# Decoder of two layers: norms inverted once per head and spread by TensorE; other PSUM banks and earlier places for the second cross attention

## The chip, the cores and the metric

One core of one Trainium2 chip runs the whole program in one launch. The metric is the time of one execution on the device in microseconds; the figure for a kernel is the median of its runs.

## The reference

A decoder with two layers works on x of shape 4 x 512 x 128 in float32 (batches B, positions T, model width D) with 16 heads of 8. Each of the six blocks adds to x what it computes from the layer norm of x. Layer 0: causal self attention, cross attention to a context of 77 positions, a mixture of 8 experts (FFN0). Layer 1: a recurrence, cross attention to the same context, a mixture of 8 experts with a shared one (FFN1). The two that the change touches:

```python
# recurrence: r, w, k, v, a, b, g are projections of x mixed with the position before
a = _l2norm(heads(proj(x_a, W_a)))          # t / max(norm over a head's 8 columns, 1e-6)
b = _l2norm(heads(proj(x_b, W_b)))
def step(S, ins):                            # S: 8 x 8 per batch and head, 512 steps
    Sa = jnp.einsum('bhvk,bhk->bhv', S, a_t)
    S = S * jnp.exp(w_t)[:, :, None, :] + Sa[..., None] * b_t[:, :, None, :] + v_t[..., None] * k_t[:, :, None, :]
    o = jnp.einsum('bhvk,bhk->bhv', S, r_t)
# then group norm over each head's 8 columns, times g = sigmoid(...), times W_o

# cross attention: 16 heads, rotary positions on q and k, a mask
scores = jnp.einsum('bqhd,bkhd->bhqk', q, k) / np.sqrt(D) + mask
out = jnp.einsum('bhqk,bhkd->bqhd', softmax(scores), v) @ wo.T + bo
```

## The kernel before

The program is written engine by engine in the order of execution, with semaphores between the engines; nothing reorders it. P = 128 positions of all four batches are a chunk, and NT = 4 chunks make the 512 positions. Columns of a tile of 512 are (batch, position). The first 662 us (layer 0's attention) are not touched. What follows is overlapped by chunk: while VectorE makes the steps of chunk c, TensorE and ScalarE compute FFN0 of the next chunks and the projections of the recurrence of chunk c+1.

The recurrence's projections (`pe_rec`) write seven times 128x512 to three banks of PSUM (`ring`), ScalarE copies five of them to SBUF and squares the two that are to be normalized (a and b). With the matrix `blk_ones` TensorE adds the squares over each head's 8 rows (L885, L888), so that the sum stands in all 8 rows; VectorE takes the maximum (`dve_rec_norms`, L904), ScalarE the root, and VectorE the reciprocal on 128x512 and the product with the bank (`dve_rec_units`, L910 and L915). `sp_rec` sends six tiles to DRAM and fetches them with (batch, head) on the partitions: 6 and 12 DMAs.

`dve_steps(dve, c, t0, t1)` makes positions t0 to t1 of chunk c, two at a time, in four instructions (L1051, L1054, L1056, L1059); `dve_dots` and the outputs' sum (L1096) come in between. GpSimd prepares coefficients for blocks of positions ahead (`pool_pairs_a`, `pool_pairs_b`) and the products of the outputs (`pool_products`, `pool_outputs`).

`out1` takes a finished chunk of outputs: TensorE's mean over a head (`blk_mean`), the deviation (`dve_out1_center`), ScalarE's square, the variance by TensorE, ScalarE's root, and in `dve_out1_norm` the reciprocal on 128x512 (L1142), the product, scale and gate; then Wo and the residual.

The cross attention of layer 1 goes by chunk c and batch b. The context's keys and values are projected once (`pe_ctx1`, `act_ctx1`, `dve_ctx1`). Per chunk: `pe_turn1` transposes the normalized x, `pe_query1` and `dve_query1` make the query with its rotation (L1260, L1270), SyncE spreads it over partitions (`sp_query1`, q_s). Per batch: `pe_scores1` writes four groups of four heads (L1296) to two banks in turn, `dve_masked1` adds the mask to each group (L1359) and takes the maximum; `act_exp1` makes 16 exponentials; `pe_probs1` transposes the 16 heads in four groups of four, all into the one bank `turn_bank` (L1313), and `act_probs1` copies each group out (p_T, L1393), which frees the bank for the next; `pe_weigh1` multiplies by the values (L1327) into `head_bank`, `act_heads1` copies (o_T, L1401), `pe_back1` transposes back (L1334) into the same `head_bank`, `dve_finish1` divides by the sum (L1372, L1374). `pe_project1` and `dve_residual1` (L1379) end a chunk. For batches 0 and 1, `pe_scores1` of batch b+2 stands between the weighing and the way back.

VectorE's order is a table by hand: slices of `dve_steps` with the FFN0's additions, norms, masks and finishes between them. Chunk 3's steps carry the cross attention of chunks 0 to 2 between them; that of chunk 3 and FFN1 (up, down and route of 8 experts, from 1598 us on) come after all steps.

## Time and profile before

| | us |
|---|---|
| median of 3 runs | 1769.18 |
| lowest and highest | 1768.32, 1782.63 |
| the profiled execution | 1780.55 |
| its span | 1778.8 |
| TensorE busy | 1381.2 (78%) |
| VectorE busy | 1078.1 (61%) |
| ScalarE busy | 633.9 (36%) |
| GpSimd busy | 445.2 (25%) |

The profiled execution is one of the same program, with its own time; the durations in the rows are its own. In the rows PE is TensorE, PEld its weight loads, DVE VectorE, ACT ScalarE, POOL GpSimd, SP SyncE. An entry in brackets at the end of a row is the idle time ahead of that instruction and what released it. The share of busy time is a mean over stages that have different limits, so the stages are read apart.

### The profile page before, as it was taken

Reading aid. Unit: us, or ns where it says so; the run is one execution under the profiler, and the core shown is the slowest. Engines: PE = TensorE matmul, PEld = TensorE weight load, DVE = VectorE, ACT = ScalarE, POOL = GpSimd, SP = SyncE. Lnnn points to the kernel's source line nnn. Section 1 sums busy time; section 2 is a strip of 40 time slices with the busy share of each in tenths; the row PEclk is TensorE's granted clock in tenths of the full one; section 3 lists DMA queues with packets and bytes.
Section 4 is the critical chain, followed back from the end, with each engine's and each line's share of the span. In section 5 each row is a group of like instructions: output and inputs, shape, how many; then the busy total and the mean of one; then the engine's idle time right before and its main releaser. Section 6 shows DMA issues by size and latency. Waiting matters only on the chain.

```text
span 1778.8 us, 23025 instructions
## 1 busy us (share of the span) xinstructions
PE 1381.2 (78%) x7876; PEld 747.9 (42%) x7876; DVE 1078.1 (61%) x3048; ACT 633.9 (36%) x1329; POOL 445.2 (25%) x854
## 2 busy tenths in 40 slices
PE   5999999999999979973278439345677774778887
PEld 2444444444434326543046227214456562553332
DVE  5666666555555302329979979997757653315553
ACT  0455655555455523430132123012324241332222
POOL 2223220000000000015546545554523311002222
PEclk7899999999898969996679659665555555555555
DMA  3000000000000101260151051141100000000000
GB/s 89 14 15 14 2 15 15 2 15 1 15 1 1 49 13 48 65 142 12 36 113 60 24 101 55 36 83 27 53 7 1 7 13 0 7 1 1 1 0 24
DMA packets 63284, 52.35 MB, mean 29 GB/s; under 512 B 6256, under 2 KB 51088, under 8 KB 63008
## 3 DMA queue, kind: packets, MB, share of 16 engines
q1 hardware_dynamic: 54856, 35.80, 8.7%
q10 hardware_dynamic: 8312, 15.09, 2.8%
q8 instruction: 63, 1.03, 0.2%
q14 instruction: 53, 0.43, 0.1%
HBM read 36.65 MB, written 8.39 MB: 25 GB/s over the span
## 4 chain that ended last, share of the span: by engine, by line
PE 28%; DVE 25%; issue 4%; ACT 4%; DMA 1%; SPq 1%; POOL 1%; ACTq 0%; POOLq 0%; DVEq 0%
DVE terms L1051 4%; DVE terms L1056 4%; PE st_bank L1313 4%; DVE hist L1059 3%; PE st_bank L1476 3%; DVE sums L1054 3%; PE st_bank L1296 2%; PE st_bank L775 2%; PE pv_bank L1296 2%; ACT p_T L1393 2%; PE st_bank L765 2%; DVE x_sb L831 1%; PE pv_bank L765 1%; PE st_bank L1327 1%; PE st_bank L1447 1%
## 5 line engine op out<-in xcount | busy, mean ns | idle before, releaser
L465 PE MATMUL st_bank<-q_t,k_t 32*128 32x512 f32 (+4 forms) x1152 | 358.9, 584 | 7.0 <-ACT probs L633 5.8
L633 ACT ACTIVATE probs<-st_bank 128x512 f32<-128x512 f32 (+3 forms) x576 | 273.6, 526 | 230.3 <-PE st_bank L465 227.0
L465 PEld LDWEIGHTS st_bank<-q_t,k_t 32*128 32x128 f32 (+1 forms) x1152 | 122.3, 184 | 183.8 <-ACT probs L633 122.4
L445 PE MATMUL smax_bank<-k_t,q_t 32*128 32x512 f32 (+3 forms) x490 | 181.3, 576 | 6.3 <-DMA k_t<-qk_f 5.6
L658 POOL TENSOR_SCALAR sdev<-meanvar 128x4 f32<-128x4 f32 x24 | 5.7, 236 | 584.5 <-DVE meanvar L535 584.5
L445 PE MATMUL mix_bank<-k_t,q_t 32*128 32x512 f32 (+3 forms) x270 | 142.8, 610 | 0.2 <-DVE turn_a L557 0.2
L485 PE MATMUL pv_bank<-probs,v_aug 128*32 128x512 f32 (+4 forms) x1152 | 138.2, 552 | 2.6 <-ACT heads_T L645 1.8
L445 PE MATMUL st_bank<-k_t,q_t 32*128 32x512 f32 (+3 forms) x264 | 136.5, 598 | 0.0
L775 PEld LDWEIGHTS st_bank<-down,hidden 128*128 128x128 f32 x1024 | 122.2, 196 | 29.6 <-DVE x_sb L831 17.6
L775 PE MATMUL st_bank<-down,hidden 128*128 128x128 f32 x1024 | 122.5, 279 | 15.1 <-DVE x_sb L831 15.1
L575 DVE TENSOR_REDUCE mx<-smax_bank 128x1 f32<-128x512 f32 x127 | 84.0, 685 | 49.4 <-PE mix_bank L445 24.5
L1051 DVE TENSOR_TENSOR terms<-hist,by_state 128x96 f32<-128x96 f32 x255 | 107.0, 420 | 6.7 <-DVE hist L1059 0.5
L1313 PE MATMUL st_bank<-ident,p 128*77 128x128 f32 x256 | 70.3, 428 | 45.7 <-ACT p_T L1393 45.7
L1059 DVE TENSOR_REDUCE hist<-terms 128x32 f32<-128x128 f32 x256 | 95.4, 373 | 8.8
L683 POOL TENSOR_SCALAR_AFFINE_SELECT probs<-probs 128x256 f32<-128x256 f32 x128 | 52.5, 411 | 158.1 <-ACT probs L633 158.1
L1056 DVE TENSOR_TENSOR terms<-sums,rows_kb 128x64 f32<-128x64 f32 x256 | 86.7, 339 | 8.7
L1385 ACT ACTIVATE p<-p,neg 128x77 f32<-128x77 f32 x256 | 65.5, 346 | 63.3 <-DVE neg L1364 63.3
L855 ACT ACTIVATE hidden<-st_bank 128x512 f32<-128x512 f32 x64 | 38.2, 597 | 136.0 <-PE st_bank L765 136.0
L1393 ACT ACTIVATE p_T<-st_bank 77x512 f32<-77x512 f32 x64 | 37.9, 593 | 126.0 <-PE st_bank L1313 126.0
L1296 PE MATMUL st_bank<-k_s,q_s 32*128 32x77 f32 x256 | 63.5, 423 | 24.8 <-DMA q_s<-turn_a 15.0
L765 PE MATMUL st_bank<-x_T,up 128*128 128x512 f32 x128 | 74.7, 668 | 6.6 <-ACT hidden L855 6.5
L1313 PEld LDWEIGHTS st_bank<-ident,p 128*77 128x77 f32 x256 | 50.2, 242 | 64.0 <-issue 63.5
(341 smaller groups left out, 2762.2 us busy)
## 6 DMA issues: line engine op xcount, KB each, us to landing
seqs<-scr_seq SPq DMA_DIRECT2D x40, 256.0 KB, 7.1
up<-in_up ACTq DMA_DIRECT2D x28, 256.0 KB, 2.9
down<-in_down ACTq DMA_DIRECT2D x28, 256.0 KB, 3.2
scr_seq<-dense SPq DMA_DIRECT2D x24, 256.0 KB, 2.3
q_t<-qk_f SPq DMA_DIRECT2D x32, 64.0 KB, 2.1
k_t<-qk_f SPq DMA_DIRECT2D x16, 73.6 KB, 2.2
x_sb<-in_x SPq DMA_DIRECT2D x4, 256.0 KB, 2.7
rope<-in_rope SPq DMA_DIRECT2D x1, 1024.0 KB, 6.0
```

The lines of the kernel that those rows point to most:

```text
L445: m = pe.matmul(to[:, 0:w], q_t[at, g, qt * P:(qt + 1) * P], k_t[at, g, 0:w], start=True, stop=True)
L465: pe.matmul(score_banks[u % 3][0:kn, 0:T - q0], k_t[at, g, k0:k0 + kn], q_t[at, g, q0:T], start=True, stop=True).then_inc(a.st, 1)
L485: m = pe.matmul(pv_bank[32 * j:32 * j + 32, q0:T], v_aug[0:kn, kt, 4 * g + j, :], probs[0:kn, (2 * v + j // 2) % NPR, j % 2, 0:T - q0], st ...
L575: dve.tensor_reduce(mx[:, G % 2, qt, j:j + 1], src, AX.X, ALU.max).then_inc(a.mx_done, 1)
L633: act.activation(probs[0:kn, q % NPR, k, 0:T - q0], score_banks[u % 3][0:kn, 0:T - q0], ACT.Exp).then_inc(a.ex, 1)
L765: pe.matmul(up_bank[k % 2], up0[:, g % WS, n * P:(n + 1) * P], x0_T[:, :], start=True, stop=True).then_inc(f.up, 1)
L775: m = pe.matmul(y_bank[g % 2][:, b * P:(b + 1) * P], hidden[:, g % 2, n, b * P:(b + 1) * P], down0[:, g % WS, n, :], start=(n == 0), stop= ...
L1051: dve.tensor_tensor(terms[:, buf, s, 0:3, :, :], prev.unsqueeze(1).to_broadcast([P, 3, I, DH]), by_state[:, buf, :, :, s].unsqueeze(2).to_ ...
L1056: dve.tensor_tensor(terms[:, buf, s, 3:5, :, :], sums[:, buf, s, :, :].unsqueeze(3).to_broadcast([P, 2, I, DH]), rows_kb[:, buf, 1:3, :, s ...
L1059: dve.tensor_reduce(hist[:, buf, s, :, :], terms[:, buf, s, 2:6, :, :].rearrange("p x i k -> p i k x"), AX.X, ALU.add).then_inc(r.step, 1)
L1296: m = pe.matmul(score_bank[n % 2][:, g * SC:(g + 1) * SC], q1_s[at, g, b * P:(b + 1) * P], k1_s[at, g, b, :], start=True, stop=True)
L1313: m = pe.transpose(turn_bank[0:SC, j * P:(j + 1) * P], p1[:, b % 2, 4 * g + j, :], ident[:, :])
```

## The change

It has three parts.

1. Norms on one row per head. `pick_row(n)` is a matrix that adds the 8 rows of each head and puts the 16 sums on rows 16n to 16n+15. Eight matmuls of 128 columns accumulate the sums for both tiles and all four batches in one 128x128 tile. The maximum, the root and the reciprocal (`dve_rec_inverse`, two positions after the maximum) work on 128x128. `pick_out` spreads the inverses back: eight matmuls of 128 columns into `mix` and `ring[0]`. The product then takes a copy in SBUF (two more copies by ScalarE, `r.raw`) and the spread inverse in PSUM. The group norm of the recurrence's output does the same with four matmuls each way (parts "var" and "spread").
2. Banks of the cross attention. Scores turn over three banks and not two, the transposed probabilities over two and not one, and the way back has a bank of its own (`back_bank`). The waits follow (`slot_bank`, `slot_free`).
3. Places. The context's projections move from behind the norms of chunk 3 to ahead of its projections on TensorE, and on VectorE from step 84 of chunk 2 to step 68; the first query from step 102 to 84; masks, finishes and the output of chunk 2 move by some 4 to 14 positions; `dve_finish1(2, 2)` stands before the last steps. GpSimd's clearing of the buffers and norms go to earlier blocks. SyncE's order is the same. In both kernels the twelve loads of chunk 3's recurrence stand ahead of k_s on SyncE's queue.

The diff, cut to its core; of VectorE's hand-written table two stretches are shown:

```diff
+        def pick_row(n):
+            return pick_in[:, P - H - H * n:2 * P - H - H * n]
...
         def pe_rec(pe, c):
...
-            pe.wait_ge(r.sq, per(c, 2, 1))
-            pe.matmul(mix, blk_ones[:, :], sq[:, 0, :], start=True, stop=True).then_inc(r.n2, 1)
+            for k in range(2):
+                pe.wait_ge(r.sq, per(c, 2, k + 1))
+                for b in range(B):
+                    m = pe.matmul(mix[:, 0:P], pick_row(4 * k + b), sq[:, k, b * P:(b + 1) * P], start=(k + b == 0), stop=(k + b == B))
+            m.then_inc(r.n2, 1)
+            pe.wait_ge(r.inv, c + 1)
             pe.wait_ge(r.kept, per(c, 5, 5))
-            pe.wait_ge(r.sq, per(c, 2, 2))
-            pe.matmul(ring[0], blk_ones[:, :], sq[:, 1, :], start=True, stop=True).then_inc(r.n2, 1)
+            for k, to in enumerate((mix, ring[0])):
+                for b in range(B):
+                    m = pe.matmul(to[:, b * P:(b + 1) * P], pick_out[:, 4 * k + b, :], nrm[:, :], start=True, stop=True)
+                m.then_inc(r.spread, 1)
...
         def dve_rec_norms(dve, c):
 
-            for k in range(2):
-                dve.wait_ge(r.n2, per(c, 2, k + 1))
-                dve.tensor_scalar(nrm[:, k, :], (mix, ring[0])[k], NORM_EPS ** 2, None, ALU.max).then_inc(r.n2f, 1)
+            dve.wait_ge(r.n2, c + 1)
+            dve.tensor_scalar(nrm[:, :], mix[:, 0:P], NORM_EPS ** 2, None, ALU.max).then_inc(r.n2f, 1)
+
+        def dve_rec_inverse(dve, c):
+            dve.wait_ge(r.n2s, c + 1)
+            dve.reciprocal(nrm[:, :], nrm_sd[:, :]).then_inc(r.inv, 1)
 
         def dve_rec_units(dve, c):
 
-            for k in range(2):
-                dve.wait_ge(r.n2s, per(c, 2, k + 1))
-                dve.reciprocal(nrm[:, k, :], sq[:, k, :]).then_inc(r.inv, 1)
-            if c:
-                dve.wait_ge(r.scr, per(c - 1, 96, 96))
-            for k in range(2):
-                dve.wait_ge(r.inv, per(c, 2, k + 1))
-                dve.tensor_tensor(dense[:, A_ + k, :], ring[(A_ + k) % 3], nrm[:, k, :], ALU.mult).then_inc(r.unit, 1)
+            for k, by in enumerate((mix, ring[0])):
+                dve.wait_ge(r.raw, per(c, 2, k + 1))
+                dve.wait_ge(r.spread, per(c, 2, k + 1))
+                dve.tensor_tensor(dense[:, A_ + k, :], dense[:, A_ + k, :], by, ALU.mult).then_inc(r.unit, 1)
...
+            for k in range(2):
+                act.activation(dense[:, A_ + k, :], ring[(A_ + k) % 3], ACT.Copy).then_inc(r.raw, 1)
...
-            for k in range(2):
-                act.wait_ge(r.n2f, per(c, 2, k + 1))
-                act.activation(sq[:, k, :], nrm[:, k, :], ACT.Sqrt).then_inc(r.n2s, 1)
+            act.wait_ge(r.n2f, c + 1)
+            act.activation(nrm_sd[:, :], nrm[:, :], ACT.Sqrt).then_inc(r.n2s, 1)
...
+        def out1_bank(c, part):
+            return ring[("mean", "var", "wo").index(part) if c < 2 else 0]
...
             elif part == "var":
                 pe.wait_ge(r.osq, c + 1)
-                pe.matmul(ring[1], blk_mean[:, :], o_sq[:, :], start=True, stop=True).then_inc(r.var, 1)
+                to = out1_bank(c, part)
+                for b in range(B):
+                    m = pe.matmul(to[:, 0:P], pick_row(b), o_sq[:, b * P:(b + 1) * P], start=(b == 0), stop=(b == B - 1))
+                m.then_inc(r.var, 1)
+            elif part == "spread":
+                pe.wait_ge(r.oinv, c + 1)
+                to = out1_bank(c, "var")
+                for b in range(B):
+                    m = pe.matmul(to[:, b * P:(b + 1) * P], pick_out[:, b, :], o_inv[:, :], start=True, stop=True)
+                m.then_inc(r.ospread, 1)
...
+        def dve_out1_inverse(dve, c):
+
+            dve.wait_ge(r.sd, c + 1)
+            dve.reciprocal(o_inv[:, :], o_sd[:, :]).then_inc(r.oinv, 1)
 
         def dve_out1_norm(dve, c):
 
-            dve.wait_ge(r.sd, c + 1)
-            dve.reciprocal(o_sq[:, :], o_sd[:, :]).then_inc(r.oinv, 1)
-            dve.wait_ge(r.oinv, c + 1)
-            dve.tensor_tensor(o_n[:, :], o_cen[:, :], o_sq[:, :], ALU.mult).then_inc(r.on, 1)
+            dve.wait_ge(r.ospread, c + 1)
+            dve.tensor_tensor(o_n[:, :], o_cen[:, :], out1_bank(c, "var"), ALU.mult).then_inc(r.on, 1)
...
+        score_bank = up_bank + [ring[2]]
+        turn_bank = [y_bank[0], mix]
+        head_bank, back_bank = y_bank[1], ring[1]
...
+        def slot_bank(c, i):
+            return score_bank[(SLOTS * c + i) % 3]
+
+        def slot_free(pe, c, i):
+
+            if i >= 5:
+                pe.wait_ge(z.masked, per(c, NPC, i - 4))
+            elif i >= 3:
+                pe.wait_ge(z.turned, per(c, 2, i - 2))
+            elif c:
+                pe.wait_ge(z.masked, per(c - 1, NPC, NPC - 2 + i))
+            elif i < 2:
+                pe.wait_ge((z.ctxTs, z.ckt)[i], 1)
+            else:
+                pe.wait_ge(r.unit, 2 * NT)
...
         def pe_query1(pe, c):
...
-                if c:
-                    pe.wait_ge(z.masked, NPC * c - 1 + n)
-                else:
-                    pe.wait_ge((z.ctxTs, z.ckt)[n], 1)
-                pe.matmul(score_bank[n], w1x[:, n, :], xT[:, :], start=True, stop=True).then_inc(z.proj, 1)
+                slot_free(pe, c, n)
+                pe.matmul(slot_bank(c, n), w1x[:, n, :], xT[:, :], start=True, stop=True).then_inc(z.proj, 1)
 
...
             for g in range(4):
                 pe.wait_ge(z.ex, per(n, H, 4 * (g + 1)))
-                if 4 * n + g:
-                    pe.wait_ge(z.pT, 4 * n + g)
+                if 4 * n + g >= 2:
+                    pe.wait_ge(z.pT, 4 * n + g - 1)
                 for j in range(4):
-                    m = pe.transpose(turn_bank[0:SC, j * P:(j + 1) * P], p1[:, b % 2, 4 * g + j, :], ident[:, :])
+                    m = pe.transpose(turn_bank[g % 2][0:SC, j * P:(j + 1) * P], p1[:, b % 2, 4 * g + j, :], ident[:, :])
                 m.then_inc(z.ptr, 1)
 
...
         def pe_back1(pe, c, b):
-            pe.wait_ge(z.o1, B * c + b + 1)
+            n = B * c + b
+            pe.wait_ge(z.o1, n + 1)
+            if b:
+                pe.wait_ge(z.hd, n)
+            elif c:
+                pe.wait_ge(z.hT, c)
+            else:
+                pe.wait_ge(r.unit, 2 * NT)
             for g in range(4):
-                m = pe.transpose(head_bank[:, g * P:(g + 1) * P], o1_T[:, g, :], ident[:, :])
+                m = pe.transpose(back_bank[:, g * P:(g + 1) * P], o1_T[:, g, :], ident[:, :])
             m.then_inc(z.o1t, 1)
 
         def pe_project1(pe, c):
             pe.wait_ge(z.hd, per(c, B, B))
-            pe.wait_ge(z.pT, per(c, 4 * B, 4 * B))
             for b in range(B):
-                m = pe.transpose(turn_bank[:, b * P:(b + 1) * P], heads1[:, b, :], ident[:, :])
+                m = pe.transpose(back_bank[:, b * P:(b + 1) * P], heads1[:, b, :], ident[:, :])
             m.then_inc(z.hdt, 1)
...
                             pe_up0(pe, c + 1, e + 2)
                 if c in (1, 2):
-                    for part in ("mean", "var", "wo"):
+                    for part in ("mean", "var", "spread", "wo"):
                         pe_out1(pe, c - 1, part)
...
                     pe_rec_turn(pe, c + 1)
+                    if c == 2:
+                        pe_ctx1(pe)
                     pe_rec(pe, c + 1)
                 if c + 2 < NT:
...
-            pe_ctx1(pe)
             pe_turn1(pe, 0)
             pe_query1(pe, 0)
...
@@ -1939,9 +2001,18 @@
                 dve_rec_mix(dve, c + 1, range(4))
                 dve_steps(dve, c, 58, 64)
                 dve_rec_mix(dve, c + 1, range(4, 7))
-                dve_steps(dve, c, 64, 72)
+                if not second:
+                    dve_norm_stats(dve, 0, z, chunk(0))
+                dve_steps(dve, c, 64, 68)
+                if not second:
+                    dve_ctx1(dve)
+                dve_steps(dve, c, 68, 72)
                 dve_rec_norms(dve, c + 1)
-                dve_steps(dve, c, 72, 80)
+                if not second:
+                    dve_norm_apply(dve, 0, z, chunk(0))
+                dve_steps(dve, c, 72, 74)
+                dve_rec_inverse(dve, c + 1)
+                dve_steps(dve, c, 74, 80)
                 dve_rec_units(dve, c + 1)
...
             dve_steps(dve, 2, 80, 84)
-            dve_ctx1(dve)
-            dve_steps(dve, 2, 84, 86)
-            dve_norm_stats(dve, 0, z, chunk(0))
-            dve_steps(dve, 2, 86, 92)
-            dve_norm_apply(dve, 0, z, chunk(0))
-            dve_steps(dve, 2, 92, 102)
             dve_query1(dve, 0)
...
```

TensorE at the norms of chunk 3's recurrence, before (mix_bank and smax_bank are the banks `mix` and `ring[0]`; L1195 and L1199 belong to `pe_ctx1`):

```order
L883 MATMUL smax_bank<-xi,w1a 128x512
L885 MATMUL mix_bank<-sq,blk_ones 128x512
L888 MATMUL smax_bank<-sq,blk_ones 128x512
L1195 MATMUL st_bank<-ident,ctx 128x77 x4
L1199 MATMUL pv_bank<-ctx_T,w1x 128x308
L1199 MATMUL st_bank<-ctx_T,w1x 128x308
```

and after (L719 is `pe_turn1`, L1310 the first query; `pe_ctx1` has gone ahead of the seven projections):

```order
L891 MATMUL smax_bank<-xi,w1a 128x512
L895 MATMUL mix_bank<-sq,pick_in 128x128 x8
L901 MATMUL mix_bank<-nrm,pick_out 128x128 x4
L901 MATMUL smax_bank<-nrm,pick_out 128x128 x4
L719 MATMUL st_bank<-ident,xn 128x128 x4
L1310 MATMUL st_bank<-xT,w1x 128x512
L1310 MATMUL pv_bank<-xT,w1x 128x512
```

The two sums of 512 columns have become eight matmuls of 128 and eight more behind VectorE's reciprocal, and the first query follows them at once.

TensorE in a round of the cross attention, chunk 0, from the way back of batch 0 to that of batch 1, before (L1334 way back, L1313 transposes, L1327 weighing, L1296 scores):

```order
L1334 MATMUL st_bank<-ident,o_T 128x128 x4
L1313 MATMUL st_bank<-ident,p 77x128 x16
L1327 MATMUL st_bank<-p_T,v_aug 32x128 x16
L1296 MATMUL st_bank<-k_s,q_s 128x77 x4
L1296 MATMUL pv_bank<-k_s,q_s 128x77 x4
L1296 MATMUL st_bank<-k_s,q_s 128x77 x4
L1296 MATMUL pv_bank<-k_s,q_s 128x77 x4
L1334 MATMUL st_bank<-ident,o_T 128x128 x4
```

and after, from the same place (L1388 way back, L1360 transposes, L1374 weighing, L1341 scores):

```order
L1388 MATMUL smax_bank<-ident,o_T 128x128 x4
L1360 MATMUL st_bank<-ident,p 77x128 x4
L1360 MATMUL mix_bank<-ident,p 77x128 x4
L1360 MATMUL st_bank<-ident,p 77x128 x4
L1360 MATMUL mix_bank<-ident,p 77x128 x4
L1374 MATMUL st_bank<-p_T,v_aug 32x128 x16
L1341 MATMUL st_bank<-k_s,q_s 128x77 x8
L1341 MATMUL pv_bank<-k_s,q_s 128x77 x4
L1341 MATMUL st_bank<-k_s,q_s 128x77 x4
L1388 MATMUL smax_bank<-ident,o_T 128x128 x4
```

The sixteen transposes into one bank are four groups that turn over `st_bank` and `mix_bank`; the scores run over three banks (two of them tiles named st_bank), and the way back writes to smax_bank.

VectorE between steps 74 and 80 of chunk 2, before (L1051 to L1059 are the steps, L1096 the outputs' sum):

```order
L1096 TENSOR_REDUCE o_seq<-o_prod 128x16x4
L1051 TENSOR_TENSOR terms<-hist,by_state 128x96
L1054 TENSOR_REDUCE sums<-terms 128x8
L1056 TENSOR_TENSOR terms<-sums,rows_kb 128x64
L1059 TENSOR_REDUCE hist<-terms 128x32
L910 RECIPROCAL nrm<-sq 128x512 x2
L915 TENSOR_TENSOR dense<-smax_bank,nrm 128x512
L915 TENSOR_TENSOR dense<-st_bank,nrm 128x512
```

and after, the inverse's place and the units' (L1065 to L1073 are the steps, L1027 the dots):

```order
L1070 TENSOR_TENSOR terms<-sums,rows_kb 128x64
L1073 TENSOR_REDUCE hist<-terms 128x32
L1027 TENSOR_REDUCE dots<-dot_prod 128x32
L921 RECIPROCAL nrm<-nrm_sd 128x128
L1065 TENSOR_TENSOR terms<-hist,by_state 128x96
L1068 TENSOR_REDUCE sums<-terms 128x8
```

```order
L1065 TENSOR_TENSOR terms<-hist,by_state 128x96
L1068 TENSOR_REDUCE sums<-terms 128x8
L1070 TENSOR_TENSOR terms<-sums,rows_kb 128x64
L1073 TENSOR_REDUCE hist<-terms 128x32
L928 TENSOR_TENSOR dense<-dense,mix_bank 128x512
L928 TENSOR_TENSOR dense<-dense,smax_bank 128x512
```

Two reciprocals of 512 columns side by side have become one of 128, six positions ahead of the products.

## Rows read from the trace of the kernel before

**Rows 1.** Windows: busy us of PE, PEld, DVE, ACT, POOL; granted clock; DMA share; GB/s.

```profile
800.00:1185.00 385.00, 211.85 (x914) 134.63 (x914) 347.40 (x968) 81.73 (x125) 213.79 (x424) 0.73 0.22 53
1185.00:1456.00 271.00, 179.09 (x1036) 139.91 (x1036) 195.38 (x527) 86.24 (x253) 92.25 (x196) 0.53 0.12 25
1437.10:1446.40 9.30, 9.30 (x73) 8.32 (x72) 4.28 (x9) 5.07 (x18) 0.00 (x0) 0.50 0.01 2
1477.40:1525.20 47.80, 18.99 (x44) 9.73 (x44) 20.37 (x63) 7.14 (x9) 5.81 (x7) 0.50 0.02 6
1525.20:1598.00 72.80, 57.55 (x357) 47.08 (x358) 16.01 (x32) 28.19 (x85) 0.00 (x0) 0.50 0.00 1
```

**Rows 2.** Lines by form, VectorE, 800 to 1186: busy, mean ns | idle before.

```profile
L910 DVE RECIPROCAL nrm<-sq 128x512 f32<-128x512 f32 x6 | 19.7, 3318 | 0.0
...
L1142 DVE RECIPROCAL o_sq<-o_sd 128x512 f32<-128x512 f32 x2 | 6.7, 3342 | 0.0
...
L904 DVE TENSOR_SCALAR nrm<-mix_bank 128x512 f32<-128x512 f32 x3 | 2.0, 681 | 0.0
```

**Rows 3.** Lines by form, VectorE, 1185.1 to 1477.4.

```profile
L1372 DVE RECIPROCAL rden<-st_bank 128x16 f32<-128x16 f32 x12 | 3.0, 250 | 12.4 <-PE st_bank L1334 12.4
```

**Rows 4.** Timeline, VectorE, 755 to 775: start, length, instruction, idle before it.

```profile
759.09 0.69 DVE L904 TENSOR_SCALAR nrm<-mix_bank 128x512 f32<-128x512 f32 x1 [3.03 <-PE mix_bank L885]
...
767.83 0.68 DVE L915 TENSOR_TENSOR dense<-st_bank,nrm 128x512 f32<-128x512 f32 x1
```

**Rows 5.** Timeline, all engines, 874 to 884.

```profile
875.62 0.85 DVE L1051 TENSOR_TENSOR terms<-hist,by_state 128x96 f32<-128x96 f32 x1
...
878.17 0.32 DVE L1051 TENSOR_TENSOR terms<-hist,by_state 128x96 f32<-128x96 f32 x1
...
882.05 0.85 POOL L1074 TENSOR_TENSOR o_prod<-hist,seqs 128x256 f32<-128x256 f32 x1
```

**Rows 6.** VectorE's waits, 1185.1 to 1456.6: us in total, times, longest.

```profile
DVE p L1359 <- PE st_bank L1296: 32.4, 21, 3.5
DVE turn_a L1270 <- PE st_bank L1260: 12.1, 2, 8.9
DVE p L1359 <- PE pv_bank L1296: 9.1, 21, 0.5
DVE x_sb L1379 <- PE st_bank L1346: 5.7, 2, 3.1
```

**Rows 7.** Timeline, TensorE, 1437 to 1453.

```profile
1438.99 1.34 PE L1296 MATMUL st_bank<-k_s,q_s 32*128 32x77 f32 x5
...
1444.47 1.11 PE L1334 MATMUL st_bank<-ident,o_T 128*128 128x128 f32 x4
...
1449.43 1.10 PE L1313 MATMUL st_bank<-ident,p 128*77 128x128 f32 x4 [0.78 <-ACT p_T L1393]
1451.31 1.10 PE L1313 MATMUL st_bank<-ident,p 128*77 128x128 f32 x4 [0.78 <-ACT p_T L1393]
```

**Rows 8.** Timeline, ScalarE, 1437 to 1453.

```profile
1437.72 4.09 ACT L1385 ACTIVATE p<-p,neg 128x77 f32<-128x77 f32 x16
...
1448.70 0.59 ACT L1393 ACTIVATE p_T<-st_bank 77x512 f32<-77x512 f32 x1 [1.29 <-PE st_bank L1313]
```

**Rows 9.** Timeline, SyncE's queue, 1160 to 1220.

```profile
1199.18 2.99 SPq L1235 DMA_DIRECT2D k_s<-k_full  x4
1210.91 2.38 SPq L1280 DMA_DIRECT2D q_s<-turn_a  x4
```

**Rows 10.** Timeline, VectorE, 1456 to 1478.

```profile
1456.00 0.69 DVE L1096 TENSOR_REDUCE o_seq<-o_prod 128x64 f32<-128x512 f32 x1 [1.92 <-POOL o_prod L1080]
...
1469.27 0.29 DVE L1374 TENSOR_TENSOR heads<-st_bank,rden 128x128 f32<-128x128 f32 x1
1477.31 0.69 DVE L1379 TENSOR_TENSOR x_sb<-x_sb,st_bank 128x512 f32<-128x512 f32 x1 [7.75 <-PE st_bank L1346]
```

**Rows 11.** Timeline, TensorE, 865 to 902.

```profile
899.28 1.15 PE L747 MATMUL mix_bank<-ident,xn 128*128 128x128 f32 x4 [31.73 <-DVE xn L783]
```

236 lines of the change are left out of this document (127 added, 109 removed).

## The prediction

> **What bounds the kernel now.** I read the windows view first, by stage of the second half; nothing of the first 662 us is touched but one load. From 800 to 1185 us VectorE is busy 347.40 of 385 us and TensorE 211.85: the recurrence's steps on VectorE set the time, so a VectorE instruction taken out there is worth its length. From 1185 to 1456 no engine is full (VectorE 195.38 and TensorE 179.09 of 271), and TensorE's clock is down to 0.53. From 1477 on, TensorE stands at 0.50, the lower of its two levels (1.2 GHz); it is busy 57.55 of 72.80 us in the last chunk's cross attention [rows 1]. Then VectorE's waits for 1185.1 to 1456.6: 63.1 us in all, of which the four largest are 59.3. 41.5 of them are masks waiting for scores (32.4 and 9.1), 12.1 the query's turn, 5.7 the residual [rows 6]. Last the timelines of TensorE and ScalarE for one round: four transposes (1.1 us) start every 1.88 us, because each group waits 0.78 us for the copy p_T of the one before. The turned probabilities have a single bank [rows 7]. So VectorE waits for TensorE, and TensorE, four times a batch, for ScalarE's copy.
>
> **The change, part by part.** The sum is made against the profiled execution, 1780.55 us (span 1778.8), which is 0.64% above the median of the runs, 1769.18; the difference is carried over to the median.
>
> A, start of the recurrence. Before, the first maximum begins at 759.09 and the second unit ends at 767.83 + 0.68 = 768.5 [rows 4]. Two reciprocals of 512 columns, 3.32 each [rows 2], stand between. After: one maximum that has to wait for both sums of squares (0.95 later, 760.04), about 0.3; a root of 128 columns, 0.35 by my estimate (a copy of 512 takes ScalarE 0.59 [rows 8]); one reciprocal of 128; four matmuls of 128 columns for the first bank, 0.6 to 1.1; the products, 1.3; and four hand-overs of 0.2. The reciprocal of 128 columns is in no row: 16 columns take 0.25 [rows 3], 512 take 3.32 [rows 2]; these are its bounds, and the line between them gives 0.94, which I take. The end comes at 760.04+0.3+0.35+0.94+0.9+1.3+0.8 = 764.6 to 764.9. **-3.8.**
>
> B, instructions gone from VectorE's full stretch. Norms of chunks 1 to 3: six reciprocals, 19.7 [rows 2], become three of 0.94: -16.9. Six maxima of 0.68 become three of about 0.3 (between 0.25 and 0.68): -3.2. Three of group norm's reciprocals, 3.34 each [rows 2], become 0.94: -7.2. The products stay at 512 columns and still read PSUM. **-27.3**; with the reciprocal at 0.25 it is -31.4, and at 3.3 -13.
>
> C, cover that goes. GpSimd prepares the next pair beneath those reciprocals; the outputs' product at 882.05, say, lies beneath one. When it runs beside steps instead, a step's product takes 0.85 where it takes 0.32 alone [rows 5]. With 1.5 for each pair of reciprocals, 1 for each single one, and 1 or 2 for the context's projections, which now stand ahead of step 80 (TensorE and VectorE have gaps there, and their instructions are the same): **+7**. Bounds: nothing, and all the work hidden, 5.0 beneath a pair and 3.3 beneath a single one, 3 x 5.0 + 3 x 3.3 = 24.9.
>
> D, VectorE's waits from step 80 of chunk 2 to the last step of chunk 3. Three things act. The turned probabilities get a second bank: groups of transposes need no longer wait for p_T, 1.88 becomes 1.04, 3.3 a batch. Scores get a third bank: 1438.99 to 1444.47 is 5.48 for a batch [rows 7], with pauses at each change of bank; I take 4.65. The way back has its own bank. A round of one batch is about 1.9 for the weighing, 5.5 for scores, 0.9 for the way back and 6.7 to 7 for transposes, 15.0 in all; it falls to 1.9 + 4.65 + 0.9 + 4.2 = 11.65. Then the places: context and first query come 18 steps earlier, so the chain of the first scores begins at step 84. This chain is SP's: before, k_s is issued at 1199.18, behind the twelve loads of the recurrence's own stage, and q_s at 1210.91 [rows 9]. I walked both orders forward with 1.6 to 1.7 us for a pair of positions (1.2 alone and up to 2 beside GpSimd) and a round of 11.65. The waits I find: masks 12 (6 for the very first, since the twelve loads still stand ahead of k_s on SP's queue and scores can't start before about 21 us behind step 80; 3 for the first of chunk 1; three of 1), queries 4, residuals 9 (5 of them the recurrence's, for its Wo), outputs 2, others 1: 28. 63.1 - 28 = **-35**. Bounds: 45 and 15 left.
>
> E, the tail of chunk 2. From the last outputs, 1456.69, to the residual at 1477.31 are 20.6 us, with two batches still to finish; the last heads are written at 1469.27, and the projection takes 8.0 from there [rows 10]. After, batch 2 finishes before the last steps and only batch 3 is left: 0.6 plus the 8.0. **-12.**
>
> F, the recurrence's output of chunk 3, 1477.4 to 1525.2, is a chain with nothing beside it (TensorE busy 18.99 of 47.80 [rows 1]). The reciprocal gives -2.4, the root on 128 columns -0.35; the spread adds four matmuls (1.1, as four of 128 columns take in [rows 7]), two hand-overs and the start of TensorE, 2.1. **-0.7.**
>
> G, cross attention of chunk 3, 72.8 us with TensorE busy 57.55 at 0.50 [rows 1]. Four batches of transposes, 3.3 each for the first three and 2.7 for the last, where o_T waits behind ScalarE's exponentials of 4.09 [rows 8]; and three batches' scores ahead of their transposes, 0.8 each. **-15.**
>
> H, FFN1: nothing changes, **0**. The same for the first 755 us.
>
> Sum: -3.8 -27.3 +7 -35 -12 -0.7 -15 = -86.8. 1780.55 - 86.8 = 1693.8 for an execution like the profiled one, and 1769.18 - 86.8 = 1682.4 for the median. I forecast 1682.
>
> What could hide in it: TensorE is now held, in order, at the wait for the inverse (step 74 instead of the norms' sums alone), and the transposes of the FFN's input stand behind it. Before, TensorE is idle 31.73 us before those transposes at 899.28 [rows 11], since VectorE's normalized input comes late; the hold ends long before. So I cost it at nothing; if that cover went, each microsecond of it would be one of FFN0.
>
> **Rivals.**
> (a) The waits come back elsewhere. With TensorE and VectorE nearly balanced (a round of 11.65 against some 5 pairs of steps plus the masks), any place put too early waits. For it: the places were moved 10 to 18 steps forward while SP's twelve loads were not, and the query's buffers are only free when SP has sent them. Against: masks' waits now are mostly of the transposes' making. 45 us of waits instead of 28, and 5 more in E: 1682 + 17 + 5 = 1704. Chance 0.20.
> (b) The change does not do what it says: a second bank gives no overlap, since ScalarE's p_T (0.59), with hand-overs of 0.7 around it, still paces the groups. For it: ScalarE waits 1.29 us for each group [rows 8] and TensorE 0.78 [rows 7]. Against: two banks share one such loop of 1.88, which makes 0.94 a group, under the 1.04 of TensorE. D would be -10, E -5, G -4: 1682 + 25 + 7 + 11 = 1725. Chance 0.08.
> (c) TensorE gets its upper level in the cross attention, because its gaps are gone. Then ScalarE sets the round: 4.09 + 5 copies of 0.59 + 0.5 = 7.5 [rows 8] instead of 11.65, four times in chunk 3 (-16), -8 in D and -4 in F and E: 1654. Against: from 1437.10 to 1446.40 TensorE is busy 9.30 of 9.30 us and its clock stays at 0.50 [rows 1]. Chance 0.10. The Trainium skill ("TensorE: Matmul & The Clock Gate", section "Part 4: PE-mode transpose") says that transposes don't count as busy time for the clock; by this the rows' 0.50 would stay, and the trace agrees as far as that gapless stretch goes.
> (d) GpSimd's hidden work comes back in full: a VectorE product with both inputs in SBUF is held for as long as GpSimd's instruction lasts, and the other way round. All 24.9 us of C appear instead of 7: 1682 + 18 = 1700. For it: the product at 875.62 takes 0.85, about as long as GpSimd's instruction beside it. Against: only two of a step's four instructions have two SBUF inputs. Chance 0.05. The Trainium skill ("SBUF — State Buffer", section "Who interferes with whom") states the exclusive lock for two inputs in SBUF; the row agrees in kind.
> (e) The slower side: the hold of TensorE at the inverse. If TensorE then stays at the lower level through all of FFN0, its 211.85 us at 0.73 become 211.85 x 0.73 / 0.50 = 309, +97, and 1682 + 97 = 1779, slower than before; it decides once more than some 87 of these 97 us are not hidden. Against: in 800 to 1185 TensorE has 173 us of idle time that would take most of it, and the 31.73 us of idle time at 899 are there already [rows 11]. Chance 0.03.
>
> **How the numbers follow.** 0.54 for the forecast, 0.20 (a), 0.08 (b), 0.10 (c), 0.05 (d), 0.03 (e). The forecast's own spread is the reciprocal's and the waits' bounds: from -4 to +14 and from -13 to +17. The range is 1655 to 1712: it takes in (c) at its edge, (a) and (d), and leaves out (b), (e) and half of (c)'s lower side, some 0.15. Within 1% is about what a measurement of this kernel can tell from no change, here 1751.5 to 1786.9. Only (e), and what lies beyond (b), reach it: faster 0.95, within 1% 0.03, slower 0.02.
>
> **What would show it right or wrong.** The changed kernel's lines view should have three reciprocals of 128x128 of 0.94 in 800 to 1185 (0.25 or 3.3: B is off). Its timeline of one round should show groups of transposes 1.04 apart, without a wait for p_T; if 1.88 stays, (b). VectorE's waits from step 80 on should sum to 28; if the masks keep 30 or more, (a), and the first place to look is the first mask behind q_s. The last outputs should lie some 9 us before the residual of chunk 2. A mean of the step's first product well above that of before speaks for (d). The granted clock should be 0.50 from the last chunk on; more is (c). An idle time of TensorE ahead of the FFN's transposes that ends with the inverse and not with the input would show (e). The forecast is wrong if the sum of D, E and G is under 45 or over 80.

## The result, and the profile after

The changed kernel takes 1682.6 us (median of 10 runs, 1674.23 to 1692.82), the one before 1773.34 (10 runs, 1768.14 to 1785.72): ratio 0.9478, 95% interval 0.9443 to 0.9514, 86 to 99 us less. The forecast was 1682. That the total fits so well is in part luck. The forecast took 86.8 us off a median of 1769.18; in these runs the median of before is 1773.34, and the change is 90.7. And the errors of the terms cancel, as the stages show: the last chunk, the start of the recurrence and two stages that were costed at nothing fell by more than forecast, the stretch with VectorE's waits by 6 us less.

I cut both profiled executions at the same events on VectorE: the first statistics of FFN0, the end of the units of chunk 0, the first step, the end of chunk 3's units (step 80 of chunk 2), the last outputs, the residual of chunk 2, the recurrence's residual of chunk 3, the residual of chunk 3, the end. Lengths in us, of the profiled executions (ends minus ends, from the timelines):

| stage | before | after | difference | terms of the forecast |
|---|---|---|---|---|
| layer 0's attention (not touched) | 659.3 | 651.3 | -8.0 | 0 |
| start of FFN0 to units of chunk 0 | 109.2 | 103.4 | -5.8 | A: -3.8 |
| to the first step | 31.2 | 28.2 | -3.0 | 0 |
| steps to the units of chunk 3 | 386.6 | 374.4 | -12.2 | B and C: -24.9 + 5.5, and some 6 of the context moved in: -13 |
| to the last outputs | 270.3 | 234.7 | -35.6 | D: -35, B -2.4, C +1.5, and some 6 of the context moved out: -42 |
| to residual 2 | 21.3 | 9.0 | -12.3 | E: -12 |
| to the recurrence's residual 3 | 32.9 | 32.3 | -0.6 | F: -0.7 |
| to residual 3 | 87.9 | 68.8 | -19.1 | G: -15 |
| FFN1 | 180.0 | 178.1 | -1.9 | H: 0 |

The first row is not the change's. Over the fourteen profiled executions of this study that stretch takes from 646 to 670 us with the same code; from 300 to 646 us TensorE's granted clock is 0.91 in the longest of them and 0.96 or 0.97 in those of 646 to 652 us. As far as these executions tell, this is what spreads the runs of one kernel. So the stages are compared apart, and a ratio of whole runs is good to some 0.7% here. The stages scatter too. In the nine kernels that share the changed kernel's norms and places, the steps up to the units of chunk 3 take 372.7 to 376.1 us; FFN1 without fillers takes 178.1 to 181.3. There is one profiled execution of each kernel, so a difference of 2 or 3 us in a long stage is not told from nothing.

VectorE's lines between the first step and step 80 of chunk 2 (busy us, mean ns | idle before), answering to [rows 2, 3]:

```profile
L1065 DVE TENSOR_TENSOR terms<-hist,by_state 128x96 f32<-128x96 f32 x168 | 73.9, 440 | 4.3
...
L1070 DVE TENSOR_TENSOR terms<-sums,rows_kb 128x64 f32<-128x64 f32 x168 | 60.7, 361 | 5.7
...
L921 DVE RECIPROCAL nrm<-nrm_sd 128x128 f32<-128x128 f32 x3 | 2.8, 943 | 0.0
...
L1171 DVE RECIPROCAL o_inv<-o_sd 128x128 f32<-128x128 f32 x2 | 1.8, 918 | 0.0
...
L917 DVE TENSOR_SCALAR nrm<-mix_bank 128x128 f32<-128x128 f32 x3 | 0.8, 281 | 0.0
```

The reciprocal of 128 columns takes 0.94 as the line between 0.25 and 3.3 had it, and the maximum 0.28. The chain at the start on VectorE's timeline, to be read against [rows 4]:

```profile
749.75 0.29 DVE L917 TENSOR_SCALAR nrm<-mix_bank 128x128 f32<-128x128 f32 x1 [3.96 <-PE mix_bank L895]
...
753.99 0.69 DVE L928 TENSOR_TENSOR dense<-dense,smax_bank 128x512 f32<-128x512 f32 x1 [0.20 <-PE smax_bank L901]
```

From the maximum to the end of the second unit are 4.93 us (753.99 + 0.69 - 749.75) where 9.42 were. VectorE's waits between step 80 and the last outputs, which answer to [rows 6]:

```profile
DVE p L1414 <- PE st_bank L1341: 17.0, 13, 6.7
DVE x_sb L1434 <- PE st_bank L1400: 6.1, 2, 3.2
DVE p L1414 <- PE pv_bank L1341: 5.3, 6, 1.3
DVE x_sb L1184 <- PE smax_bank L1161: 4.6, 1, 4.6
```

With 1.9 for the outputs 34.9 us instead of 63.1; the forecast had 28. The query's waits are gone altogether (4 were left in the forecast), the masks keep 22.3 (12). One wait of 6.7 for the first mask is the one I named (6): it stands behind SyncE's twelve loads. The rest is mostly a pattern I had not seen: 1.2 to 1.3 us for the fourth group in eight of the twelve batches:

```profile
1180.99 0.48 DVE L1414 TENSOR_TENSOR p<-st_bank,mask1c 128x308 f32<-128x308 f32 x1 [6.74 <-PE st_bank L1341]
...
1196.29 0.48 DVE L1414 TENSOR_TENSOR p<-st_bank,mask1c 128x308 f32<-128x308 f32 x1 [1.31 <-PE st_bank L1341]
```

TensorE's waits in the same stretch show where it comes from:

```profile
PE st_bank L1341 <- DVE p L1414: 20.6, 5, 7.8
...
PE pv_bank L1341 <- DVE p L1414: 9.5, 3, 3.8
```

TensorE has written three groups into the three banks and stands still until VectorE's first mask of the batch frees one, 30.1 us in eight batches, seven of which are among the eight above; the fourth group's scores begin only then, and VectorE, three masks later, waits for them. So in most batches of this stretch it is VectorE that sets the pace now.

The round itself, TensorE in the last chunk, against [rows 7]:

```profile
1460.98 1.18 PE L1374 MATMUL st_bank<-p_T,v_aug 77*32 77x128 f32 x32
...
1462.70 0.27 PE L1341 MATMUL pv_bank<-k_s,q_s 32*128 32x77 f32 x1
...
1467.11 1.06 PE L1360 MATMUL st_bank<-ident,p 128*77 128x128 f32 x4
1467.96 1.06 PE L1360 MATMUL mix_bank<-ident,p 128*77 128x128 f32 x4
1469.00 1.10 PE L1360 MATMUL st_bank<-ident,p 128*77 128x128 f32 x4
1469.90 1.06 PE L1360 MATMUL mix_bank<-ident,p 128*77 128x128 f32 x4
1470.89 1.18 PE L1374 MATMUL st_bank<-p_T,v_aug 77*32 77x128 f32 x32
```

The transposes run without a wait here, 0.85 to 1.04 apart, as the forecast said (one group of the batch before still waited 0.42). The weighing takes 1.18 where it took 1.94 and a score 0.27 where it took 0.41. From one weighing to the next are 9.91 us (1470.89 - 1460.98), where the forecast had 11.65. Windows of 1 us, with the granted clock ahead of the DMA's share:

```profile
1459.00:1460.00 1.00, 0.60 (x3) 0.64 (x4) 0.22 (x2) 0.73 (x2) 0.00 (x0) 0.50 0.00 0
1460.00:1461.00 1.00, 1.00 (x11) 0.84 (x9) 0.00 (x0) 0.46 (x1) 0.00 (x0) 0.70 0.00 0
1461.00:1462.00 1.00, 1.00 (x33) 0.72 (x32) 0.00 (x0) 1.00 (x4) 0.00 (x0) 1.00 0.00 0
1463.00:1464.00 1.00, 1.00 (x18) 1.00 (x16) 0.70 (x2) 1.00 (x5) 0.00 (x0) 1.00 0.00 0
1464.00:1465.00 1.00, 1.00 (x8) 1.00 (x8) 0.70 (x2) 1.00 (x5) 0.00 (x0) 0.51 0.00 0
...
1470.00:1471.00 1.00, 1.00 (x9) 0.69 (x11) 0.00 (x0) 0.59 (x2) 0.00 (x0) 0.58 0.00 0
1471.00:1472.00 1.00, 1.00 (x33) 0.64 (x32) 0.00 (x0) 1.00 (x4) 0.00 (x0) 1.00 0.00 0
```

The clock goes to its upper level behind the four groups of transposes and falls back before the scores are done, in both rounds of this stretch. By stage, to be read against [rows 1] (steps, stretch, last chunk, FFN1):

```profile
782.90:1157.30 374.40, 233.70 (x1034) 157.76 (x1034) 337.65 (x983) 83.68 (x132) 213.02 (x416) 0.74 0.23 55
1157.30:1392.00 234.70, 154.53 (x1102) 126.55 (x1100) 187.07 (x510) 88.78 (x261) 96.40 (x207) 0.62 0.14 29
...
1433.40:1502.10 68.70, 51.46 (x366) 41.38 (x366) 20.88 (x48) 29.81 (x87) 1.27 (x2) 0.60 0.02 5
1502.10:1680.00 177.90, 150.83 (x480) 59.63 (x478) 85.41 (x253) 50.27 (x90) 40.65 (x38) 0.54 0.02 6
```

Between step 80 and the last outputs the granted clock is 0.62 and in the last chunk 0.60, where 0.53 and 0.50 stood.

### The profile page after: what moved, and what is told of

The parts are those of the page before. It is cut to its first block, busy times and chain, and to the rows that moved or that the text cites. A ratio compares the mean times of both kernels' runs of the same rounds, so it can differ in the third digit from the quotient of the medians.

```text
span 1680.2 us, 23374 instructions
## 1 busy us (share of the span) xinstructions
PE 1349.8 (80%) x8044; PEld 745.5 (44%) x8044; DVE 1049.6 (62%) x3040; ACT 631.7 (38%) x1333; POOL 447.8 (27%) x854
## 4 chain that ended last, share of the span: by engine, by line
DVE 29%; PE 22%; issue 3%; ACT 2%; SPq 2%; DMA 2%; POOL 1%; ACTq 0%; POOLq 0%; DVEq 0%
DVE terms L1065 5%; DVE terms L1070 5%; DVE hist L1073 4%; DVE sums L1068 3%; PE st_bank L1531 3%; PE st_bank L779 2%; PE st_bank L1341 2%; PE st_bank L769 2%; DVE x_sb L835 1%; PE pv_bank L769 1%; SPq L982 1%; PE st_bank L1502 1%; PE smax_bank L1519 1%; DVE o_seq L1110 1%; DVE mx L1417 1%
## 5 line engine op out<-in xcount | busy, mean ns | idle before, releaser
L469 PE MATMUL st_bank<-q_t,k_t 32*128 32x512 f32 (+4 forms) x1152 | 352.3, 571 | 7.0 <-ACT probs L637 5.8
L1065 DVE TENSOR_TENSOR terms<-hist,by_state 128x96 f32<-128x96 f32 x255 | 108.1, 424 | 6.4
L1073 DVE TENSOR_REDUCE hist<-terms 128x32 f32<-128x128 f32 x256 | 95.6, 373 | 8.8
L1341 PE MATMUL st_bank<-k_s,q_s 32*128 32x77 f32 x352 | 58.7, 365 | 44.7 <-DMA q_s<-turn_a 24.2
L1341 PEld LDWEIGHTS st_bank<-k_s,q_s 32*128 32x128 f32 x352 | 54.3, 268 | 50.3 <-DMA q_s<-turn_a 27.3
L835 DVE SCALAR_TENSOR_TENSOR x_sb<-st_bank,gates,x_sb 128x128 f32<-128x128 f32 x128 | 35.9, 343 | 60.9 <-PE st_bank L779 60.9
L769 PE MATMUL pv_bank<-x_T,up 128*128 128x512 f32 x128 | 70.3, 633 | 0.0
```

Source lines behind the costliest of these rows:

```text
L469: pe.matmul(score_banks[u % 3][0:kn, 0:T - q0], k_t[at, g, k0:k0 + kn], q_t[at, g, q0:T], start=True, stop=True).then_inc(a.st, 1)
L769: pe.matmul(up_bank[k % 2], up0[:, g % WS, n * P:(n + 1) * P], x0_T[:, :], start=True, stop=True).then_inc(f.up, 1)
L1065: dve.tensor_tensor(terms[:, buf, s, 0:3, :, :], prev.unsqueeze(1).to_broadcast([P, 3, I, DH]), by_state[:, buf, :, :, s].unsqueeze(2).to_ ...
L1073: dve.tensor_reduce(hist[:, buf, s, :, :], terms[:, buf, s, 2:6, :, :].rearrange("p x i k -> p i k x"), AX.X, ALU.add).then_inc(r.step, 1)
L1341: m = pe.matmul(slot_bank(c, i)[:, g * SC:(g + 1) * SC], q1_s[at, g, b * P:(b + 1) * P], k1_s[at, g, b, :], start=True, stop=True)
```

## The experiments

Unless said otherwise, each is compared with the kernel before by the ratio of its runs, and by the stages of its own profiled execution. A ratio is to runs of the kernel before that were made beside it (medians 1769.19 to 1782.98), so it need not be the quotient of the medians in the table. "Stretch" is from the units of chunk 3 to the last outputs, "last chunk" from the recurrence's last residual to that of chunk 3, "tail" from the last outputs to residual 2, "steps" from the first step to the units of chunk 3.

| kernel | median | ratio, interval | steps | stretch | tail | last chunk | waits of VectorE in the stretch |
|---|---|---|---|---|---|---|---|
| before | 1773.34 | | 386.6 | 270.3 | 21.3 | 87.9 | 63.1 |
| changed | 1682.60 | 0.9478 (0.9443 to 0.9514) | 374.4 | 234.7 | 9.0 | 68.8 | 34.9 |
| norms only | 1742.36 | 0.9818 (0.9759 to 0.9876) | 367.2 | 271.0 | 21.0 | 87.6 | 64.3 |
| places only | 1767.86 | 0.9974 (0.9936 to 1.0013) | 392.6 | 269.3 | 10.4 | 87.8 | 66.3 |
| banks and places | 1726.45 | 0.9705 (0.9635 to 0.9775) | 393.8 | 236.3 | 9.0 | 69.2 | 34.4 |
| norms and banks | 1695.67 | 0.9549 (0.9471 to 0.9626) | 367.6 | 241.5 | 13.3 | 68.8 | 36.7 |
| one turn bank | 1723.32 | 0.9684 (0.9603 to 0.9765) | 376.1 | 255.4 | 10.5 | 85.0 | 54.7 |
| two score banks | 1701.03 | 0.9579 (0.9496 to 0.9662) | 373.1 | 243.4 | 9.0 | 69.4 | 42.9 |
| way back in the head bank | 1691.05 | 0.9537 (0.9472 to 0.9603) | 374.5 | 236.7 | 9.0 | 68.9 | 36.0 |
| one turn bank, gaps filled | 1699.06 | 0.9544 (0.9462 to 0.9625) | 375.0 | 236.4 | 8.2 | 77.8 | 36.5 |
| k_s and q_s first | 1682.39 | 0.9496 (0.9423 to 0.9568) | 373.7 | 226.9 | 9.0 | 69.2 | 27.2 |
| tune 1 | 1678.33 | 0.9410 (0.9326 to 0.9495) | 373.9 | 226.5 | 9.0 | 70.0 | 26.7 |
| tune 2 | 1662.60 | 0.9388 (0.9310 to 0.9466) | 374.4 | 214.5 | 9.0 | 68.7 | 14.2 |
| tune 2, FFN1's gap filled | 1658.32 | 0.9355 (0.9278 to 0.9431) | 372.7 | 216.5 | 9.0 | 69.1 | 15.9 |

**The three parts apart.** Norms only: the functions of part 1 with the banks and orders of before. Against the kernel before, VectorE's order changes by the inverse's place alone; against the changed kernel, the banks are those of before:

```diff
                 dve_rec_norms(dve, c + 1)
-                dve_steps(dve, c, 72, 80)
+                dve_steps(dve, c, 72, 74)
+                dve_rec_inverse(dve, c + 1)
+                dve_steps(dve, c, 74, 80)
```

```diff
-        score_bank = up_bank + [ring[2]]
-        turn_bank = [y_bank[0], mix]
-        head_bank, back_bank = y_bank[1], ring[1]
+        score_bank = up_bank
+        turn_bank, head_bank = y_bank
```

> The kernel before with part 1 alone (norms and group norm inverted on 128 columns and spread by TensorE; banks and places as before). My theory: parts A, B, C and F of the sum, without the context's move: -4 -27 +6 -1, about -26, so some 1747 beside 1773, ratio 0.985. From the first step to the end of chunk 3's units VectorE should be busy some 19 us less than before. Rival: the reciprocals covered GpSimd's work (24.9 us) and all of it comes back: -4 at most, ratio 0.998. Rival: a part of the 27 us is lost in waits for TensorE, since three of the seven are in the stretch where VectorE waits anyway: -20.

It came out at -27 by the medians and at -1.8%, some 32 us, by the ratio. The steps' stage is 19.4 us shorter, which is B's 24.9 less 5.5 of C. Most of the 5.5 can be read from the steps' products: 168 of each, at 430 and 350 ns before.

```profile
L1065 DVE TENSOR_TENSOR terms<-hist,by_state 128x96 f32<-128x96 f32 x168 | 74.3, 443 | 4.4
...
L1070 DVE TENSOR_TENSOR terms<-sums,rows_kb 128x64 f32<-128x64 f32 x168 | 61.5, 366 | 5.7
```

443 and 366 ns now: 168 x (13 + 16) = 4.9 us. Another 1.0 is in the gate's product on 128x512 behind the group norm (692 ns before, 1193 now, twice). So some 6 us come back of the 21.6 that were hidden in this stage (3 x 5.0 + 2 x 3.3), and the rival by which all of it comes back falls. The single reciprocal of the group norm in the stretch saves nothing (270.3 and 271.0): VectorE waits there anyway, as the second rival said of that part. It is 2.4 us of 27.

Banks and places: the changed kernel with the functions of the norms of before.

```diff
-            for k, by in enumerate((mix, ring[0])):
-                dve.wait_ge(r.raw, per(c, 2, k + 1))
-                dve.wait_ge(r.spread, per(c, 2, k + 1))
-                dve.tensor_tensor(dense[:, A_ + k, :], dense[:, A_ + k, :], by, ALU.mult).then_inc(r.unit, 1)
+            for k in range(2):
+                dve.wait_ge(r.n2s, per(c, 2, k + 1))
+                dve.reciprocal(nrm[:, k, :], sq[:, k, :]).then_inc(r.inv, 1)
...
```

> The changed kernel with the norms of before (blk_ones, reciprocals of 512 columns); banks and places of the change stay. If the parts add up: 1682.6 + 26 = 1709, ratio to before 0.963. If the banks and places need the early spread (or the early release by the units) to pay, it is above 1720.

Its median is 1726, above the 1709 expected and above 1720, and by the total that would be the second case. The ratio's interval (0.9635 to 0.9775) is wide, though, and the profiled execution had 670.3 us in layer 0's attention, 19 more than the changed kernel's. Behind layer 0 it is 32.6 us longer than the changed kernel, where 26 were expected: 19.4 in the steps (393.8), 5.9 up to the units of chunk 0, 1.6 ahead of the first step, 0.6 at the recurrence's last residual, and 1.6 in the stretch, 0.4 in the last chunk and 3.2 in FFN1, these three within the scatter or close to it. So the parts add up by stages to 7 us, and no stage shows that the banks need the new norms.

Norms and banks: the changed kernel with the orders of before on all engines.

```diff
+            pe_ctx1(pe)
             pe_turn1(pe, 0)
...
             dve_steps(dve, 2, 80, 84)
+            dve_ctx1(dve)
+            dve_steps(dve, 2, 84, 86)
+            dve_norm_stats(dve, 0, z, chunk(0))
+            dve_steps(dve, 2, 86, 92)
+            dve_norm_apply(dve, 0, z, chunk(0))
+            dve_steps(dve, 2, 92, 102)
             dve_query1(dve, 0)
...
```

> The changed kernel with the hand-written orders of before (places of context, query, masks, finishes), new norms and new banks. My theory: the banks shorten TensorE's round (15.0 to 11.65), which pays in the last chunk (-15 to -19) whatever the places, and in the steps' stretch only as far as VectorE waited for the round: waits 63 before, 40 here. Two batches are left after the last outputs: 17 instead of 20.6 there. -26 -17 -20 -3 = -66, 1707, ratio 0.963. Rival: the places alone made the gain of the steps' stretch, the banks only that of the last chunk: -26 -17 = 1730, ratio 0.976.

Places only: the orders of the change with norms and banks of before.

> The kernel before with the orders of the change alone: context at step 68, query at 84, masks and finishes earlier; norms and banks as before. My theory: with a round of 15.0 TensorE can't follow the earlier masks, so most of the earlier places turn into waits; -5 to -15, 1758 to 1768. If the places were the main cause of the gain after step 80, it is -40, 1733.

These two show where D came from. Norms and banks is at 1696 where 1707 was expected, and the rival by which the places alone made the gain of the stretch falls: it is 241.5 with the places of before. Steps and stretch together take 609.1 us with norms and banks (367.6 + 241.5), and 609.1 with the places as well (374.4 + 234.7): the new places gain nothing there that can be told, they move 7 us from one side of step 80 to the other. They gain 4.3 us in the tail (13.3 and 9.0). Alone, on the kernel before, they cost 5 us in these two stages (392.6 + 269.3 = 661.9 beside 656.9) and gain 10.9 in the tail; by the ratio no difference can be told. That is less than the 5 to 15 us expected of them. The first query at step 84 and the masks 10 positions earlier turned into waits: those for masks are 42.8 us, beside 41.5. So what the stretch gained is the banks', as far as these stages can tell.

Not all of the 7 us is the context's work. Part 3 also moved GpSimd's clearing of the buffers, and in the changed kernel it lies beside a normalization of VectorE:

```profile
1110.82 5.39 DVE L545 TENSOR_SCALAR xn<-x_sb,meanvar,rstd 128x128 f32<-128x128 f32 x4
...
1111.21 1.12 POOL L1219 MEMSET k_s<- 128x1232 f32 x1
1112.27 1.80 POOL L1220 MEMSET q_s<- 128x2048 f32 x1
1114.01 1.80 POOL L1221 MEMSET v_aug<- 77x2048 f32 x1
```

With norms and banks alone, where the clearing is elsewhere, the same four instructions take 1.10 us:

```profile
1128.81 1.10 DVE L545 TENSOR_SCALAR xn<-x_sb,meanvar,rstd 128x128 f32<-128x128 f32 x4
```

VectorE goes on when the third of GpSimd's clearings has ended, 4.3 us late. Banks and places has the same 4.3 us. The clearing at another block was not tried; if it cost nothing there, the places would be worth these 4.3 us in the steps.

**The banks apart.**

```diff
-        turn_bank = [y_bank[0], mix]
+        turn_bank = [y_bank[0], y_bank[0]]
...
-                if 4 * n + g >= 2:
-                    pe.wait_ge(z.pT, 4 * n + g - 1)
+                if 4 * n + g:
+                    pe.wait_ge(z.pT, 4 * n + g)
```

> The changed kernel with both turns of the transposed probabilities in one bank. My theory: groups of transposes start 1.88 us apart again and not 1.0, 3.3 us a batch: +13 in the last chunk, and +10 to +20 in the steps' stretch, where VectorE would wait longer for masks; 1683 + 28 = 1711. Rival (the copy paces the groups with two banks as well): no difference, 1683.

```diff
-        score_bank = up_bank + [ring[2]]
+        score_bank = up_bank
...
-            if i >= 5:
-                pe.wait_ge(z.masked, per(c, NPC, i - 4))
+            if i >= 4:
+                pe.wait_ge(z.masked, per(c, NPC, i - 3))
```

> The changed kernel with two banks for scores and not three. My theory: 0.8 us a batch that TensorE waits for masks, +3 in the last chunk and about as much before: 1688. Rival: the third bank hides nothing, since VectorE comes late to the masks anyway and TensorE then waits for it in order: more than +10, as TensorE can no longer run a batch of scores ahead.

```diff
-        head_bank, back_bank = y_bank[1], ring[1]
+        head_bank, back_bank = y_bank[1], y_bank[1]
...
             if b:
-                pe.wait_ge(z.o1, n)
+                pe.wait_ge(z.hd, n)
```

> The changed kernel with the way back in the bank of the weighed heads, as before the change, so that weighing batch b+1 waits for VectorE's finish of batch b. My theory: costs little in the last chunk (VectorE is free there), and a few us in the steps' stretch where a finish stands behind steps: +3 to +10. Rival: nothing.

Without the second turn bank the stretch is 20.7 us longer, the last chunk 16.2 and the tail 1.5: 38, where I had expected 28. The third score bank is worth 8.7 in the stretch and 0.6 in the last chunk; my theory of 0.8 a batch everywhere was wrong, since in the last chunk VectorE is free for the mask at once. That TensorE may run ahead of VectorE's steps, as the rival had it, fits both figures, at a little less than its 10 us. The way back's own bank gives 2.0 and 0.1, which is within the scatter of the stages.

The groups of transposes, with one turn bank:

```profile
1485.50 1.11 PE L1360 MATMUL st_bank<-ident,p 128*77 128x128 f32 x4 [1.27 <-ACT p_T L1448]
...
1489.26 1.11 PE L1360 MATMUL st_bank<-ident,p 128*77 128x128 f32 x4 [0.77 <-ACT p_T L1448]
1490.30 1.94 PE L1374 MATMUL st_bank<-p_T,v_aug 77*32 77x128 f32 x32
...
1493.39 0.42 PE L1341 MATMUL st_bank<-k_s,q_s 32*128 32x77 f32 x1
```

They read as before the change: 1.88 apart, 0.77 of wait, weighing 1.94, a score 0.42. But 3.3 us a batch make 13 in the last chunk and not 16, and the difference between this row's weighing and the changed kernel's (1.94 and 1.18) can't come from a bank. In the windows of the profiled executions the clock of the last chunk falls into two groups: 0.60 to 0.62 in all nine kernels with two turn banks, 0.50 to 0.52 in before, norms only, places only and one turn bank.

**What raises the clock.** The next experiment keeps the single bank and its wait, and gives TensorE something to do meanwhile:

```diff
                 m.then_inc(z.ptr, 1)
+                if g < 3:
+                    for j in range(3):
+                        pe.transpose(mix[:, j * P:(j + 1) * P], ident[:, :], ident[:, :])
```

> one_turn with three transposes of the identity into the bank left free between the groups of the transposed probabilities; they have no use, and the output is as before. It asks what raised TensorE's clock to 0.60 in the last chunk's cross attention of the kernels with two such banks. If it is that TensorE has no gaps between the transposes, the clock rises here too (0.58 or more in the last chunk), and a round gets shorter than one_turn's 15 us, about 13.5: -5 in the last chunk. If it is not, the clock stays at 0.50 to 0.52 and the last chunk takes 85 us or more.

```profile
1478.89 0.85 PE L1364 MATMUL mix_bank<-ident 128*128 128x128 f32 x3
1479.88 1.11 PE L1360 MATMUL st_bank<-ident,p 128*77 128x128 f32 x4
...
1481.76 0.77 PE L1360 MATMUL st_bank<-ident,p 128*77 128x128 f32 x4
1482.46 1.18 PE L1377 MATMUL st_bank<-p_T,v_aug 77*32 77x128 f32 x32
...
1484.25 0.27 PE L1341 MATMUL st_bank<-k_s,q_s 32*128 32x77 f32 x1
```

```profile
1175.00:1411.40 236.40, 164.21 (x1210) 132.64 (x1208) 187.13 (x511) 88.95 (x261) 95.53 (x207) 0.68 0.13 29
1452.00:1529.80 77.80, 57.57 (x402) 45.10 (x402) 20.99 (x48) 29.96 (x87) 1.26 (x2) 0.63 0.02 4
```

In the first fence the fillers (L1364) stand between the groups, the weighing takes 1.18 and a score 0.27. In the second are the stretch and the last chunk: the clock is 0.68 and 0.63, against 0.53 and 0.52 with one turn bank alone. The stretch falls from 255.4 to 236.4 us, the last chunk from 85.0 to 77.8, the ratio from 0.9684 to 0.9544. The groups still start 1.88 us apart (1479.88 and 1481.76), so the bank's wait stays. So work without use gives 19 us in the stretch, nearly the 20.7 that the second bank gives, and 7 of the bank's 16 in the last chunk; that the clock is a cause of its own is shown. How much of the bank's gain is the clock's is not: the fillers raise the clock further than the bank does (0.68, beside 0.62 in the changed kernel's stretch). By the rise alone, 0.09 of 0.15, it would be some 11 of the 20.7 us, by my estimate; 19 is what the larger rise gave. What in the fillers raises the clock is not shown either: in [rows 1] TensorE had no gap for 9.30 us and stayed at 0.50.

**Waits that are left.** SyncE's order first:

```diff
             for k, n in enumerate((R_, W_, K_, V_, A_, B_)):
...
+            if c == 3:
+                sp_ctx1(sp)
+                sp_query1(sp, 0)
             sp.wait_ge(r.scr, per(c, 96, 96))
...
-            sp_ctx1(sp)
-            sp_query1(sp, 0)
```

> The changed kernel with SyncE's k_s and first q_s ahead of the twelve loads of chunk 3's recurrence. VectorE's wait for the first mask (6.7 us in the profile, at 1181) should go, as the scores start some 8 us earlier; the loads of chunk 3 arrive some 6 us later, with some 40 us to spare. My theory: -5 to -7, 1677. Rival: the wait reappears at the next mask, because TensorE's rounds set the pace: -1.

```profile
DVE p L1417 <- PE st_bank L1344: 10.7, 11, 1.3
...
DVE p L1417 <- PE pv_bank L1344: 4.8, 5, 1.3
```

The wait for the first mask is gone and the stretch is 7.8 us shorter; the wait did not come back. The ratio (0.9496) can't tell this from nothing.

```diff
+            dve_steps(dve, 3, 48, 52)
+            dve_finish1(dve, 1, 0)
+            dve_steps(dve, 3, 52, 54)
             dve_out1_residual(dve, 2)
             dve_norm_stats(dve, 2, z, chunk(2))
-            dve_steps(dve, 3, 48, 52)
-            dve_finish1(dve, 1, 0)
-            dve_steps(dve, 3, 52, 56)
+            dve_steps(dve, 3, 54, 56)
```

> sp_first with the residuals of the recurrence's chunk 2 and of the cross attention's chunks 0 and 1 two to six positions later. The three waits (4.6, 3.2, 1.9 in the steps' stretch) should go: 227 to 218 us from the units to the last outputs, some 1674. If TensorE's rounds set the pace, the waits come back at the masks and the stretch stays at 225 or more.

It gained 0.4 us in the stretch: the waits came back at the masks (23.6 us, where 15.5 stood), as the second case said, and are 26.7 in all against 27.2.

```diff
-            dve_masked1(dve, 0, 0)
-            dve_steps(dve, 2, 98, 108)
+            dve_masked1(dve, 0, 0, 0)
+            dve_steps(dve, 2, 98, 100)
+            dve_masked1(dve, 0, 0, 1)
+            dve_steps(dve, 2, 100, 108)
```

> tune1 with ten of the masks split: three groups, two positions of steps, then the fourth group and the maximum, so that VectorE does not wait 1.3 us for the fourth group's scores. -8 to -10 against tune1 if VectorE sets the pace; 0 or slower if TensorE then waits that much longer for the exponentials.

```profile
DVE p L1417 <- PE st_bank L1344: 9.9, 8, 3.1
...
DVE p L1417 <- PE pv_bank L1344: 0.9, 2, 0.5
```

The stretch falls by 12.0 us to 214.5, all of it waits (26.7 to 14.2), somewhat more than the 8 to 10 expected if VectorE sets the pace. So TensorE's rounds, to which tune 1 pointed, held VectorE only as long as a mask was taken in one piece; an exponential that starts two positions later costs nothing. The granted clock of the stretch also rose, from 0.61 to 0.66; its share was not told apart.

```diff
+            for j in range(8):
+                pe.transpose(y_bank[0][:, (j % 4) * P:(j % 4 + 1) * P], ident[:, :], ident[:, :])
             for k in range(2):
                 pe.wait_ge(m1.ssq, per(c, 2, k + 1))
```

> tune2 with eight transposes of the identity ahead of TensorE's wait for the shared expert's hidden values (1.8 us, once for each of FFN1's four chunks); they have no use. In FFN1 TensorE is busy 153 of 180 us at a clock of 0.54. If filling this gap is enough for the clock as it was among the transposed probabilities, FFN1 takes 5 to 15 us less than 178 and the clock is 0.60 or more; if not, the fillers' own time stands behind the hidden values' wait and it takes 178 to 181.

```profile
1477.00:1654.00 177.00, 153.72 (x527) 64.41 (x526) 86.14 (x253) 50.09 (x90) 40.64 (x38) 0.58 0.02 6
```

FFN1 takes 171.5 us instead of 178.1, its clock is 0.58 instead of 0.54: the time is in the expected range, the clock below the 0.60 expected. This version beats both kernels: 1658.3 us, ratio to before 0.9355 (0.9278 to 0.9431). Against the changed kernel it is 24 us by the medians and 25 by the stretch (18.2) and FFN1 (6.6).

## Why the prediction was right, and where not

- What bounds the kernel: right. The steps' stage follows VectorE's instructions one for one (norms only, -19.4 for 24.9 taken out and 5.5 come back), the last chunk follows TensorE's round. In the stretch I had both nearly balanced; after the change VectorE sets the pace in most batches (30.1 us of TensorE's waits are for its masks).
- A, -3.8: the chain itself fell by 4.5 by the rows (9.42 to 4.93), the stage by 5.8; kernels with the new norms have 103.3 to 106.6 us in this stage and those with the old 106.7 to 109.3. Right.
- B, -27.3: right in the steps' stage (-25.0 by the rows, 24.9 forecast), with the reciprocal at 0.94. The 2.4 of it in the stretch were worth nothing.
- C, +7: right; some 6 in the steps' stage by norms only, which excludes rival (d) and its 18 us more. That GpSimd's clearing would fall beside a normalization and cost 4.3 us was not in the sum.
- D, -35, is the term that was too large, and it was off in its reasons. The waits fell by 28.2 and not 35: I had left out the 1.3 us at the fourth group's mask, which eight of twelve batches pay, and the masks keep 22.3 instead of 12. And I gave the places a share that they don't have (0 by norms and banks against the changed kernel). The whole stretch missed by as much, -35.6 where the terms give -42; that the round is shorter than I had it could not help where TensorE stands waiting for a mask.
- E, -12: right (-12.3), of which 8 come with the banks and then 4.3 with the places. The two overlap: the places alone, on the old banks, give 10.9.
- F, -0.7: right (-0.6).
- G, -15: the term was too small, -19.1. The second turn bank is worth 16.2 of it where 12.6 had been worked out, and the third score bank 0.6 where I had 2.4. What was missing is the clock, 0.60 instead of 0.50: with it a round is 9.9 us and not 11.65.
- H, 0: -1.9 in one pair of executions; other kernels have 178.1 to 181.3, so this is within the scatter. The cause of the 3.0 ahead of the first step stays open; the 8.0 of layer 0 is spread, as above.
- Of the signs named ahead, the sum of D, E and G lies inside its bounds (35.6 + 12.3 + 19.1 = 67.0), but the waits are 34.9 and not 28, and the last chunk's clock is 0.60 and not 0.50.
- Rival (a), waits that come back elsewhere: in a small part, 35 instead of 28, and at another place than named.
- Rival (b): excluded by the rows of the round and by one turn bank.
- Rival (c), the upper clock: this is the part that I had too low at 0.10. It is not all or nothing: the clock is up for a part of each round, 0.60 on average, not 1. The evidence against it, a stretch of 9.30 us with TensorE busy throughout and the clock at 0.50, was real, but it was one stretch; and 7.3 us of it are weighing and scores, so it says little on transposes, though the prediction has it agree with the rule on them.
- The rule of the Trainium skill ("TensorE: Matmul & The Clock Gate", section "Part 4: PE-mode transpose"), that transposes don't count as busy time for the clock, is against what runs here show: fillers that are transposes of the identity, and nothing else, took the last chunk's clock from 0.52 to 0.63. The fillers are in float32.
- Rival (e), TensorE held at the inverse: excluded. Its wait there is 5.0 us at chunk 1 (18.5 over three chunks), and the transposes of the FFN's input still wait for the input, not for the hold, to be read against [rows 11]:

```profile
857.30 2.07 PE L901 MATMUL mix_bank<-nrm,pick_out 128*128 128x128 f32 x8 [5.04 <-DVE nrm L921]
...
877.25 1.15 PE L751 MATMUL mix_bank<-ident,xn 128*128 128x128 f32 x4 [16.17 <-DVE xn L787]
```

In the steps' stage the clock is 0.74, beside 0.73.

## What to carry to other kernels

Where several groups turn over one bank and each waits for a copy, a second bank can be worth more than the wait, if TensorE's granted clock is at its lower level: fill the gap with useless work of the same engine as an experiment of its own, which shows whether the clock is part of the price, and compare the clocks before the gain is shared out. Split a masked or reduced batch at the group that arrives last, and put other work in between. When work of GpSimd is moved, look at which VectorE instruction it then lies beside: 4.7 us of clearing held one back by 4.3 here. When the runs of a kernel scatter by 1%, cut the profile at common events and compare stages; here a part of 0.5% (the 7.8 us of k_s and q_s first) that no ratio could tell came out, while parts of 2 us did not.

## What the runs showed of the hardware

TensorE's granted clock moved between its two levels within a round of 10 us: 0.50 during the transposes, 1.00 from the weighing on, 0.50 again with the last scores, in both rounds of the rows above. In the last chunk before, with gaps of 0.77 us between groups of transposes of 1.1, it was 0.50 through 88 us. With one turn bank it was 0.52, and three useless transposes in each gap brought it to 0.63. Eight of them ahead of a wait of 1.8 us brought FFN1 from 0.54 to 0.58. GpSimd's work that had been hidden beneath 21.6 us of reciprocals cost some 6 us when it ran beside other VectorE work instead: the two products of a pair of positions got 13 and 16 ns longer on average, their reductions (373 and 220 ns before) at most 1 ns. Four normalizations of 128x128 took 5.39 us beside three clearings by GpSimd and 1.10 without them.
